# Eight strided stores in place of 32 at the chunk boundary of a token scan

**Profile.** How to read it: one execution, slowest core, us unless ns; L and a number is a source line. 1 busy time by engine, 2 the same in 40 slices (tenths; PEclk the granted TensorE clock), 3 DMA queues, 4 the chain that set the end, 5 groups by cost and what they waited for, 6 DMA issues and landing times. The chain is left out here.

```text
span 5741.9 us, 99590 instructions
## 1 busy us (share of the span) xinstructions
PE 3460.7 (60%) x30334; PEld 2547.7 (44%) x30335; DVE 3199.0 (56%) x12081; ACT 1487.8 (26%) x6136; POOL 537.8 (9%) x629
## 2 busy tenths in 40 slices
PE   6773104999234666757676666767576588208860
PEld 4442003776122554545454554545454456106640
DVE  3335422554453878868687878868685543621111
ACT  2221001333121323323232323323232254102210
POOL 0000471000661000000000000000000000040022
PEclk8886557999665555555555555555555587559985
DMA  5102113222321010010101010010101000014431
GB/s 162 45 0 75 40 49 90 77 78 81 105 88 39 17 31 18 19 30 17 32 17 32 17 31 19 19 30 17 32 17 55 32 1 0 1 37 121 134 104 30
DMA packets 357848, 264.06 MB, mean 46 GB/s; under 512 B 92452, under 2 KB 310741, under 8 KB 355349
## 3 DMA queue, kind: packets, MB, share of 16 engines
q1 hardware_dynamic: 341031, 225.31, 13.8%
q0 software_dynamic: 16384, 33.59, 2.0%
HBM read 161.64 MB, written 97.62 MB: 45 GB/s over the span
## 5 line engine op out<-in xcount | busy, mean ns | idle before, releaser
L1443 PE MATMUL banks<-scan_prod_e,scan_same_b 128*128 128x64 f32 x1728 | 402.1, 425 | 120.9 <-DVE scan_prod_e L1673 120.3
L1443 PEld LDWEIGHTS banks<-scan_prod_e,scan_same_b 128*128 128x128 f32 x1728 | 378.1, 330 | 170.2 <-DVE scan_prod_e L1673 170.2
L2062 POOL MEMSET mha_head<- 128x8 f32 x1 | 0.1, 104 | 2806.3 <-POOLq L80 2806.3
L1511 PEld LDWEIGHTS banks<-scan_w2K_T,scan_base_p 128*64 128x64 f32 x4096 | 229.1, 224 | 49.1 <-ACT scan_w2K_T L1627 36.8
L1511 PE MATMUL banks<-scan_w2K_T,scan_base_p 128*64 128x2 f32 x4096 | 240.0, 247 | 0.0
L2534 DVE COPY experts_y<-banks 128x256 f32<-128x256 f32 x64 | 27.2, 425 | 327.6 <-PE banks L2492 327.6
L842 PE MATMUL banks<-w_up,experts_xT 128*128 x576 | 209.1, 445 | 0.3 <-DVE experts_xT L881 0.3
L1462 PE MATMUL banks<-ident,scan_no 32*16 32x32 f32 x2048 | 77.6, 230 | 214.6 <-DVE scan_no L1803 214.0
L1656 ACT COPY scan_oT<-banks 128x32 f32<-128x32 f32 x256 | 47.5, 185 | 599.2 <-PE banks L1462 599.2
L642 POOL DMA_INDIRECT dispatched<-dispatch_stage,dispatch_put x192 | 197.3, 1028 | 57.4 <-issue 57.4
L2517 ACT ACTIVATE experts_hT<-banks,experts_b1T 128x256 f32<-128x256 f32 x256 | 107.4, 471 | 350.6 <-PE banks L2479 349.1
(11 more groups left out here) (634 smaller groups left out, 9420.6 us busy)
## 6 DMA issues: line engine op xcount, KB each, us to landing
scan_in_rep<-record SPq DMA_DIRECT2D x524, 64.2 KB, 1.9
experts_w<-in_L_ffn_w_dram SPq DMA_DIRECT2D x128, 256.0 KB, 2.9
experts_x<-dispatched SPq DMA_DIRECT2D x288, 64.0 KB, 1.8
results<-experts_y SPq DMA_DIRECT2D x288, 64.0 KB, 1.6
dispatched<-attn_zeros SPq DMA_DIRECT2D x1, 16384.0 KB, 59.9
record<-scan_in_rec SPq DMA_DIRECT2D x8, 1028.0 KB, 4.1
dispatched<-attn_zeros SPq DMA_DIRECT2D x1, 8192.0 KB, 88.1
scan_keep_all<-keep SPq DMA_DIRECT2D x8, 1024.0 KB, 6.6
```

The lines of the kernel that those rows point to most:

```text
L1443: mm = pe.matmul(A_, same_b[:, :], prod_e[:, i, :], start=i == 0, stop=i == last - 1)
L1511: pe.matmul(XT_[half, 2 * p:2 * p + 2], base_p[:, p, :], w2K_T[:, 2 * p:2 * p + 2], start=False, stop=False)
```

**Old kernel.**

| what | value |
|---|---|
| time, median of three runs | 5757.58 us |
| profiled execution, its time and span | 5743.58 us, span 5741.9 us |
| PE (matmul) busy | 3460.7 us, 60% |
| DVE (VectorE) busy | 3199.0 us, 56% |
| ACT (ScalarE) busy | 1487.8 us, 26% |
| POOL (GpSimd) busy | 537.8 us, 9% |
| stores of the reads | 256 issues of 2.0 KB, from 2123.8 to 4400.5 us, median 1.4 us to landing |
| start of the staging stores of l0 | 8 issues, 1822.9 to 4083.0 us |

**Reference program.**

```python
def step(carry, tok):
    slots, St = carry
    q = tok @ sb_wq + sb_bq
    a = jax.nn.softmax(jnp.einsum('bd,bnd->bn', q, slots) / scale, -1)
    read = jnp.einsum('bn,bnd->bd', a, slots)
    slot_out = read @ sb_wo + sb_bo
    ...
    slots = (1 - g) * slots + g * (a[..., None] * wr[:, None, :])
    ...
    slots = (1 - g2) * slots + g2 * supd
    out = slot_out + xh @ op_w + op_b
    return ((slots, St), out)
```

**Change tried.** The loops over quarter j and kind k stay; the loop over the four rows i of a quarter is taken into the transfer. One transfer now takes four slots of 32 partitions (every second slot) to four rows of `kappa[k]`. The pieces are as before: 16 tokens, 64 bytes. The counts that other waits compare with go from 33 to 9 a chunk.

```diff
--- before.py
+++ after.py
@@ -1370,10 +1370,8 @@
                     sp.wait_ge(S["reads_done"], c * CH + CH)
                     for j in range(J):
                         for k in range(2):
-                            for i in range(CH // J):
-                                slot = 2 + 2 * i + 1 - k
-                                sp.dma_start(mem.kappa[k][bass.ds(c * CH + J * i + j, 1), :, bass.ds(c * CH, CH)].rearrange("s b t -> (s b) t"),
-                                             reads[B * j:B * j + B, slot, :]).then_inc(S["reads_stored"], 16)
+                            sp.dma_start(mem.kappa[k][bass.ds(c * CH, CH), :, bass.ds(c * CH, CH)].rearrange("(i j) b t -> j b i t", j=J)[j, :, :, :],
+                                         reads[B * j:B * j + B, 3 - k::2, :]).then_inc(S["reads_stored"], 16)
                     sp.dma_start(mem.kdelta[:, bass.ds(c * CH, CH)], reads[0:B, DELTA, :]).then_inc(S["reads_stored"], 16)
                 for n in range(3):
                     sp.wait_ge(loaded[n], 64 * (Z.STEPS // 4 + 1))
@@ -1381,7 +1379,7 @@
                 sp.wait_ge(S["rows_loaded"], 16 * 8 * (Z.CHUNKS) + 1)
                 sp.wait_ge(S["coefs_loaded"], 16 * 4 * Z.CHUNKS + 1)
                 sp.wait_ge(S["keep_loaded"], 16 * Z.CHUNKS + 1)
-                sp.wait_ge(S["reads_stored"], 16 * 33 * Z.CHUNKS + 1)
+                sp.wait_ge(S["reads_stored"], 16 * 9 * Z.CHUNKS + 1)
 
             @block.gpsimd
             def _(pool):
@@ -1769,7 +1767,7 @@
                         mul(kap_b[:, 0:last, :], same_b[:, 0:B].unsqueeze(1).to_broadcast([P, last, B]), kap[:, 0:last].unsqueeze(2).to_broadcast([P, last, B])).then_inc(S["kap_ready"], 1)
                         step.tick(mul(keep[:, :], omg[:, :], col(tau, Z.OMG2)))
                         if tau == 0:
-                            dve.wait_ge(S["reads_stored"], c * (16 * 33) + 1)
+                            dve.wait_ge(S["reads_stored"], c * (16 * 9) + 1)
                         step.settle()
                         total(reads[:, 1:last, tau], prod_a[:, 1:last, :]).then_inc(S["reads_done"], 1)
                         step(mul(coefs[:, 0:last, :], coefs[:, 0:last, :], over_n(keep[:, :], last)))
```

**Predicted.** Where the change acts, a chain through memory, not arithmetic, was taken as the bound: 42 us at seven boundaries plus about 8 us at the scan's end, less 3 to 4 us for the broadcast, about 47 us, gives 5710 us, range 5686 to 5735.

**Outcome.** The kernel now needs 1.0% less time.

| | before | after |
|---|---|---|
| time, median | 5759.84 us (5735.37 to 5765.77, 4 runs) | 5696.08 us (5694.14 to 5699.36, 4 runs) |
| span of the profiled execution | 5741.9 us | 5695.7 us |
| VectorE's wait for the load of the base scores, all 8 chunks | 61.0 us | 14.1 us |
| first broadcast's issue to the last one's (seven boundaries) | 2260.27 us | 2212.85 us |
| last broadcast's issue to the next stage's first load | 20.42 us | 11.64 us |

The ratio of the times is 0.9898, 95% interval 0.9874 to 0.9923: about 1% faster, 44 to 73 us.

A forecast was written before the change was run, and what follows sets the result against it.

The forecast's parts named there:

- The main cause: At each chunk's end, SyncE's queue issues 32 small stores (18.42 us), delaying the staging store; VectorE stands idle 7.17 us.
- The step that the queue would have time to spare: At a chunk's end, eight issues may take 2.0 us each before SyncE's queue is late for ScalarE's copy.
- The size of a boundary: Between chunks, the staging store starts 5.5 us earlier; 6 us gained at each of seven boundaries, 42 us.
- The end of the scan: After the last chunk, the next stage's first load no longer waits behind the small stores: about 8 us gained.
- The cost to the 1 MB broadcast: At each boundary, stores crowding into the broadcast's landing might cost 0.5 us, taking off 3 to 4 us.
- The prediction's way to a slower kernel: At each boundary, 1,024 64-byte pieces delay broadcast or instruction loads 8 us or more; about 5764 us; slower 0.03.
- The sum: Over the scan, 50 us from boundaries and end, less 3 to 4 us for the broadcast: about 47 us.
- the likeliest case: For the whole kernel, a time of 5710 us; faster by over 0.5% given 0.82.

**Why the prediction was right.**

**The main cause is issue time in one program-ordered DMA queue.** Before the change the queue of SyncE was still issuing 32 small stores of the finished reads when ScalarE had the next chunk's base scores ready to be stored, and VectorE could not start the chunk until these had been stored and loaded back. With eight stores the queue is back before that copy, and VectorE's wait for the load fell from 61.0 to 14.1 us over the eight chunks; the end of the scan, from the last broadcast's issue to the next stage's first load, fell from 20.42 to 11.64 us. (The broadcast is the 1 MB load of `keep_all` that the queue issues ahead of the small stores, once a chunk; the stretch from the first broadcast's issue to the last one's holds the seven boundaries between chunks.) That is the gain, and it is shown by a run without the change: with all 32 stores kept and only the base scores' store and load issued by ScalarE, the time was 5706.8 against 5755.0 us and the stretch of the seven boundaries 42.5 us shorter, while the end of the scan, where nothing had been moved, stayed at 20.51 us.

**The step that the queue would have time to spare was right.** The prediction allowed each of the eight stores 2.0 us before the queue would be late; the first boundary's took 6.43 / 8 = 0.80 us each. The allowance was reckoned too wide, since it left out the store of `kdelta` and the turn of the loop that come between the eighth store and the staging store: of the 16.18 us from the first small store to the end of ScalarE's copy their 0.5 and 2.8 us have to come off, and (16.18 - 3.3) / 8 is 1.6 us. The margin was large enough that this did not matter. With 16 stores VectorE waited 14.8 us in all, about as with eight (14.1), and the time was 5695.4 us; with 24 it waited 39.0 us and the time was 5717.1 us. The gain at the boundaries is a threshold, not a price for each store: with 16 stores in place of eight nearly all of it was there. At the end of the scan, where ScalarE's last copy is done sooner (10.4 us behind the broadcast's issue), 16 stores already cost 1.0 us more than eight, 24 cost 4.9 us and 32 cost 8.8 us.

**The size of a boundary was a little low.** The prediction took 6 us for each of seven boundaries, 42 us, from two of them (5.5 us, the delay of the staging store at the first, and about 6.7 us at a later one). The stretch measured 2260.27 before and 2212.85 us after, 47.4 us or 6.8 us each. The one boundary from which the first figure came was among the cheapest: idle times of VectorE before ran from 7.06 to 10.38 us, after from 1.63 to 1.87. Of each boundary's gain 2.7 us in the mean is not the issue of the stores at all but the turn of the queue's loop, which used to begin only behind them and now passes while the queue waits. At the first boundary before, the last small store was issued at

```profile
2142.44 0.32 SPq L1377 DMA_DIRECT2D kdelta<-scan_reads  x1
```

and the staging store at 2145.58 us, 2.8 us behind the end of that issue.

**The end of the scan was right:** 8 us forecast, 8.8 measured. Now ScalarE's last copy, which ends 10.4 us behind the last broadcast's issue, sets the end.

**The cost to the 1 MB broadcast did not come.** The prediction took off 0.5 us a boundary because the small stores crowd into the time in which the broadcast lands. From the broadcast's issue to VectorE's product on it took 6.68 us before and 6.64 us after, in the mean of seven. The stores took longer to land instead: 1.4 us from issue to landing before, with 2 KB each, and 3.2 us after, with 8 KB each (medians), and nobody waits for them until the next chunk's first token. The prediction's way to a slower kernel, a delay of 8 us or more at each boundary, went through this broadcast too and did not come.

**The sum.** Forecast were 47 us and 5710 us, range 5686 to 5735; the two traces show 47.4 + 8.8 = 56.2 us in the scan, and the medians differ by 63.8 us (44 to 73 by the interval): 5696.1 us, 14 us below the likeliest case. The 9 us by which the forecast for the scan was short are the 5.4 us at the boundaries, the 3 to 4 us taken off for the broadcast and 0.8 us at the end. The two profiled spans differ by only 46.2 us: 56.2, less 1.3 us ahead of the first broadcast and less 8.7 us behind the scan; the profiled execution before (5743.6 us) was 16 us faster than the median of its kernel. The stages behind the scan, whose code was not touched, took between 1336.6 and 1354.1 us over six traces, so the few us between 56 and 64 cannot be told from spread.

**What to carry to other kernels.**

Ask of every transfer in a program-ordered queue what stands behind it: here an issue of half a microsecond cost nothing at a boundary until the first transfer on the critical chain was late, and then nearly in full, with the turn of the queue's loop on top. So find the slack (here the queue must be done with its stores some 13 us behind the broadcast's issue, an estimate from the copy's end at 16.0 us less 2.7 us for the turn) and merge issues until they fit; below that nothing more is gained at that place. Moving the critical transfer to another queue is the other remedy, but then look at what the freed queue issues beside it.

**What the runs showed of the hardware that was not expected.**

- Small loads from a second queue, issued at the same time, slowed the load that mattered. With the base scores' load issued by ScalarE, VectorE's product came 3.6 us behind the load's issue where the queue of SyncE was busy with its 32 stores, and 6.2 us where it issued eight loads of pairs and rows at that moment. The stretch of the seven boundaries then took 20.0 us more than in the changed kernel with everything in one queue.
- The Trainium skill, "DMA: Bandwidth & Descriptors", "Issuing engines are not separate DMA queues", says that starting transfers on several engines only saves the initiating sequencer's time, "which is usually small relative to the DMA itself". Here that time was what counted: 32 issues held the queue for 18.42 us, a transfer landed 1.4 us behind its issue (median), and taking the critical transfer out of that queue gave 42.5 us.
- The first stores behind the broadcast are issued more slowly than the rest: in the kernel before, eight took 5.5 us in the mean of seven boundaries (0.69 each), the next 24 took 13.5 us (0.56 each), and in the changed kernel one issue took up to 2100 ns where the median was 381 ns. What holds it was not tried.
- TensorE's clock differed between the two traces in the same stretch behind the scan. Over 20 us, with the same 81 GB/s of transfers, 0.67 of full speed was granted in the mean before, where the clock rose to its upper level (2.4 GHz) for 6.8 us, and 0.50 (1.2 GHz) throughout after. In the 20 us ahead of that rise TensorE had been busy for 18.54 us at 0.50, and in the same 20 us of the changed kernel for 18.54 us too, without a rise. The stretch does not explain the 8.7 us lost behind the scan by itself: in the run with 32 stores and the base scores' transfers on ScalarE it had 0.50 as well, and what lies behind the scan took 1336.6 us, the shortest of the six traces. The longest, 1354.1 us, had a granted clock of 0.71 over the whole of it, the changed kernel 0.70 with 1346.7 us. What makes the difference stays open.
